# Two lookup tables to a pass and two samples to a dot product, with the dense layers moved behind the next tile, in a DLRM tower

**Profiler page.** The page is one execution under the profiler, slowest core; times in us unless marked ns, Lnnn a source line. Parts: engine busy times, 40 slices in busy tenths (PEclk is TensorE's granted clock), DMA queues, the critical chain, the costliest instruction groups (busy, mean ns, idle before and its releaser), DMA issues.

```text
span 139.1 us, 3823 instructions
## 1 busy us (share of the span) xinstructions
PE 121.6 (87%) x1612; PEld 103.6 (74%) x1612; DVE 89.6 (64%) x205; ACT 90.1 (65%) x161; POOL 61.9 (45%) x50
## 2 busy tenths in 40 slices
PE   0089999999999999999999876997999899997793
PEld 0077887668887777688888766986898789986791
DVE  3498899999999999999990364115712463136211
ACT  3198999999998898999994553224713461336121
POOL 3588787788889888988898200000000000000000
PEclk9999999999999999999999999999999999999999
DMA  2999857788767665574992100000000000000000
GB/s 63 325 388 358 276 136 230 233 269 250 261 220 226 204 240 175 207 229 129 424 363 68 42 5 0 5 0 5 5 0 0 7 5 5 0 7 5 0 0 5
DMA packets 7683, 18.66 MB, mean 134 GB/s; under 512 B 1777, under 2 KB 2801, under 8 KB 7538
## 3 DMA queue, kind: packets, MB, share of 16 engines
q1 hardware_dynamic: 6242, 15.74, 33.0%
q0 software_dynamic: 1280, 2.62, 6.2%
q10 hardware_dynamic: 144, 0.05, 0.2%
HBM read 18.41 MB, written 0.00 MB: 132 GB/s over the span
## 4 chain that ended last, share of the span: by engine, by line
PE 46%; DVE 25%; ACT 13%; issue 11%; DMA 4%; SPq 0%; ACTq 0%
DVE onehot L383 14%; PE acc_ps L518 14%; PE dots_ps L492 13%; PE acc_ps L457 7%; ACT cols L295 6%; DVE table_lo L390 6%; PE acc_ps L451 5%; PE h_ps L533 5%; DMA table_raw<-picked_tables 4%; DVE z L277 3%; ACT table_hi L295 3%; ACT distance L313 2%; PE turn_ps L472 2%; DVE z L270 1%; ACT onehot L317 1%
## 5 line engine op out<-in xcount | busy, mean ns | idle before, releaser
L249 POOL DMA_INDIRECT rows<-tbl,ids_sb x40 | 60.9, 1522 | 14.9 <-issue 11.9
L383 DVE TENSOR_SCALAR onehot<-ids_row,row_number 128x512 fp32r<-128x512 int32 x116 | 47.3, 479 | 3.8 <-DMA ids_row<-ids_picked 3.0
L451 PE MATMUL acc_ps<-onehot,table_hi 128*128 128x512 f32 x136 | 35.6, 407 | 0.4 <-ACT table_hi L295 0.4
L457 PE MATMUL acc_ps<-onehot,table_lo 128*128 128x512 f32 x136 | 34.8, 399 | 0.2 <-DVE table_lo L390 0.2
L451 PEld LDWEIGHTS acc_ps<-onehot,table_hi 128*128 128x128 f32 x136 | 26.3, 196 | 7.1 <-ACT table_hi L295 1.6
L457 PEld LDWEIGHTS acc_ps<-onehot,table_lo 128*128 128x128 f32 x136 | 25.2, 190 | 7.4 <-DVE table_lo L390 2.2
L295 ACT ACTIVATE cols<-acc_ps 128x512 f32<-128x512 f32 x20 | 22.2, 1154 | 3.7 <-PE acc_ps L457 2.9
L295 ACT ACTIVATE z<-dots_ps 25x160 f32<-25x160 f32 (+4 forms) x56 | 13.7, 257 | 14.2 <-PE dots_ps L492 13.6
L492 PE MATMUL dots_ps<-cols 128*32 128x26 f32 x1024 | 18.0, 191 | 4.6 <-issue 3.7
L492 PEld LDWEIGHTS dots_ps<-cols 128*32 128x32 f32 x1024 | 17.0, 113 | 6.0 <-issue 4.7
L518 PE MATMUL acc_ps<-z,w_sb 128*128 128x128 f32 x160 | 19.0, 277 | 2.4 <-DVE z L277 2.4
(11 more groups left out here) (26 smaller groups left out, 45.6 us busy)
## 6 DMA issues: line engine op xcount, KB each, us to landing
table_raw<-picked_tables SPq DMA_DIRECT2D x12, 512.0 KB
ids_row<-ids_picked SPq DMA_DIRECT2D x16, 256.0 KB
table_raw<-picked_tables SPq DMA_DIRECT2D x4, 640.0 KB
w_sb<-w SPq DMA_DIRECT2D x1, 1792.0 KB, 8.5
rows<-tbl,ids_sb POOLq DMA_INDIRECT x40, 4.1
w_sb<-w SPq DMA_DIRECT2D x1, 512.0 KB
dense_sb<-dense SPq DMA_DIRECT2D x1, 256.0 KB, 5.7
ids_sb<-ids ACTq DMA_DIRECT2D x1, 52.0 KB, 3.8
```

Source lines behind the costliest of these rows:

```text
L249: nc.gpsimd.indirect_dma_start(rows[:, t % GATHER_RING, n, :], None, tables[f][:, :], index).then_inc(rows_in[t][g], 16)
L383: nc.vector.tensor_scalar(onehot[:, k % 2, c, :], ids_row[:, k % IDS_RING, :], row_number[PICK_CHUNKS[k]][:, c:c + 1], None, ALU.is_equal) ...
L451: nc.tensor.matmul(acc_ps[k % 2][:], table_hi[:, k % 2, c, :], onehot[:, k % 2, c, :], start=(c == 0), stop=False)
L457: last = nc.tensor.matmul(acc_ps[k % 2][:], table_lo[:, k % 2, c, :], onehot[:, k % 2, c, :], start=False, stop=(c == PICK_CHUNKS[k] - 1))
```

**Starting point.**

| | us |
|---|---|
| median of 3 runs (lowest to highest) | 141.43 (141.07 to 141.57) |
| the profiled execution | 141.21 |
| its span in the profile | 139.1 |
| busy: PE / PEld | 121.6 / 103.6 |
| busy: DVE / ACT / POOL | 89.6 / 90.1 / 61.9 |

**Task.**

```python
e = stack([tbl_f[ids[:, f]] for f in range(26)], axis=1)       # 512 x 26 x 128
combined = concatenate([dense[:, None, :], e], axis=1)         # 512 x 27 x 128
inter = einsum('bnd,bmd->bnm', combined, combined)[:, TRIU_I, TRIU_J]
h = concatenate([dense, inter, dense], axis=1)                 # 512 x 607
h = maximum(h @ W_top1 + b_top1, 0)                            # 512
h = maximum(h @ W_top2 + b_top2, 0)                            # 256
y = h @ W_top3
```

**Modification.** The kernel after does the following.

- **Fewer picked tables.** 14 instead of 16 (12 of 1000 rows and 2 of 1250); 12 tables are gathered, in three groups of four, with 48 indirect DMAs.
- **Pairs.** Two tables share a pass. One comparison makes the one-hots of both over 1024 columns; one subtraction makes both low parts (2048 elements a partition). The pair of long tables is a pass of 2 chunks (rows from 1024 on) and one of 8; with the six short pairs there are eight passes and 232 pick matmuls instead of 272. The one-hot buffer is single and handed over chunk by chunk (`chunk_done`). The table buffers are a ring of three passes.
- **Low parts a pass ahead.** DVE makes the low part of pass p+1 behind the one-hots of pass p (`LO_AFTER`).
- **ACT at the start** turns the dense features first and rounds the first tables behind that.
- **Two samples a matmul.** `dots` loads 2x32 columns as weights and moves 2x26; only the diagonal blocks are read. There are 64 matmuls (128 instructions) a tile. Sample order is permuted on the host so that even and odd samples land apart.
- **Another layout of z**: 4 chunks instead of 5, filled in two layers that overlap; `b_top1` is a row of `w1` against a row of ones in `z`. Layer 1 has 32 instructions for `z` instead of 40, and its relu is one instruction on each engine.
- **Layers behind the next dots**: `dots(t+1)` stands before `layer1(t)` and `layer2(t)`.
- **POOL**: the ring has three tiles, so the gathers of tile 3 wait for tile 0's turns. Before `dots(0)` PE waits until groups 0 and 1 of tile 3 have landed, that is 44 of the 48 gathers; the last four wait on POOL until `dots(1)` is done.

```diff
-NUM_PICKED = 16
+NUM_PICKED = 14
+PAIRS = NUM_PICKED // 2
-IDS_RING = 6
+IDS_RING = 2
+PASS_RING = 3
-GATHER_RING = 4
+GATHER_RING = 3
+PICK_TURNS = {NP - 3: [(0, 0)], NP - 2: [(0, 1)], NP - 1: [(0, 2), (1, 0)]}
+PAUSES = {(3, 2): 1}
+LANDED_FIRST = [(3, 0), (3, 1)]
+LO_AFTER = [[0], [1, 2]] + [[p + 1] for p in range(2, NP - 1)] + [[]]
+LAYERS = [[(30, 23), (30, 19), (30, 5), (28, 1)],
+          [(8, 2), (10, 7), (15, 11), (19, 15)]]
+CHUNKS = 4
+PARTS = [(0, QUAD // 2), (QUAD // 2, QUAD)]
...
         @block.gpsimd
...
+                    if (t, g) in PAUSES:
+                        pool.wait_ge(dots_done, 2 * (PAUSES[t, g] + 1))
...
         @block.scalar
...
+            copy(cols[:, :, NODES + REPEATS.index(0)], dense_turned_ps).then_inc(dense_moved, 1)
+            split_hi(0)
+            for p in range(NP):
+                if ACT_CHUNKS[p]:
+                    measure(p)
+                if p + 1 < NP:
+                    split_hi(p + 1)
+                if ACT_CHUNKS[p]:
+                    finish_onehot(p)
+                if p >= 1:
+                    for t, g in PICK_TURNS.get(p - 1, ()):
+                        move_group(t, g)
+                    if PASSES[p - 1][4]:
+                        move_picked(PASSES[p - 1][0])
...
+            for t in range(TILES):
+                move_group(t + 2, 0)
+                if t + 1 < TILES:
+                    evacuate(t + 1, 0, 0)
+                activate1(t)
+                for g in range(2, NG):
+                    move_group(t + 2, g)
+                if t + 1 < TILES:
+                    evacuate(t + 1, 0, 2)
                 activate2(t)
...
         @block.vector
...
+                for c in range(DVE_CHUNKS[p]):
+                    used = last_use(p, c)
+                    if used:
+                        dve.wait_ge(chunk_done, used)
+                    nc.vector.tensor_scalar(onehot[:, c], ids_row[:, pair % IDS_RING],
+                                            row_number[first_row][:, c:c + 1], None,
+                                            ALU.is_equal).then_inc(onehot_ready["vector"], 1)
...
+            for p in range(NP):
+                make_onehot(p)
+                for q in LO_AFTER[p]:
+                    split_lo(q)
+                for t, g in PICK_TURNS.get(p, ()):
+                    move_group(t, g)
...
         @block.tensor
...
+                if t == 0:
+                    pe.wait_ge(first_moved, 2)
+                    for u, g in LANDED_FIRST:
+                        pe.wait_ge(rows_in[u][g], 16 * len(GROUPS[g]))
...
+                    for b in range(b0, b1):
+                        for g in range(2):
+                            first = t * P + 2 * QUAD * g + 2 * b
+                            two = cols[:, first:first + 2, :]
+                            last = nc.tensor.matmul(dots_ps[2 * QUAD * g:2 * QUAD * (g + 1), b, :, 0:NODES - 1],
+                                                    two.rearrange("d b n -> d (b n)"), two[:, :, 1:NODES],
+                                                    start=True, stop=True)
...
+            dots(0)
+            layer1_dense(0)
+            dots(1)
+            turn(2, 0)
+            turn(2, 1)
+            layer1(0, range(H1_ACT))
+            for g in range(2, NG):
+                turn(2, g)
+            layer1(0, (H1_ACT,))
+            layer2(0)
+            for t in range(1, TILES):
+                if t + 1 < TILES:
+                    dots(t + 1, between=lambda: layer3(t - 1))
+                    turn(t + 2, 0)
+                    turn(t + 2, 1)
+                layer1_dense(t)
+                if t + 1 == TILES:
+                    layer3(t - 1)
+                layer1(t, range(H1_ACT))
+                for g in range(2, NG):
+                    turn(t + 2, g)
+                layer1(t, (H1_ACT,))
+                layer2(t)
             layer3(TILES - 1)
```

More of the change, by code:

```diff
@@ L71 @@
+CHUNKS = 4
+BIAS_QUAD, BIAS_ROW = 3, P - 1
 H1, H2 = 512, 256
 K1, K2 = H1 // P, H2 // P
-FIRST_GROUPS = 2
-EARLY_GROUPS = 2
 H1_ACT = 3
+PARTS = [(0, QUAD // 2), (QUAD // 2, QUAD)]
 def pair_rows():
[L80 to L88, removed]
+    held = {}
+    for quads in LAYERS:
+        for q, (rows, c0) in enumerate(quads):
+            for k in range(CHUNKS):
+                for r in range(rows):
+                    held[QUAD * q + r, k] = (SLOT_NODE[r], c0 + k)
+    at = {}
+    for place, (i, c) in held.items():
+        if i != c:
+            at[min(i, c), max(i, c)] = place
+    assert len(at) == NODES * (NODES - 1) // 2
@@ L89, in pair_rows @@
     out = []
-    for part, chunk, i, c in places:
+    for (i, c), (part, chunk) in at.items():
         a, b = sorted((NODE_AT[i], NODE_AT[c]))
@@ L93, in pair_rows, with mover @@
     return out
[L96 to L103, removed]
+def mover(t, g):
+    return ["scalar", "scalar", "vector"][g] if t == 0 else ["scalar", "vector"][g % 2]
 def moved_count(engine, tile, group):
@@ L109, in moved_count, with pieces_of, pieces_before, build @@
                if (t, g) <= (tile, group))
-def build(nc, dense, ids, ids_picked, picked_tables, tables, w1, w2, w3, b1, b2, out):
+def pieces_of(t):
+    return PARTS if t == 0 else [(0, QUAD)]
+def pieces_before(t):
+    return sum(len(pieces_of(u)) for u in range(t))
+def build(nc, dense, ids, ids_picked, picked_tables, tables, w1, w2, w3, b2, out):
     with ExitStack() as ctx:
@@ L258, in move_turned, with move_columns, move_under @@
                  bank[:, 0:n1 - n0, :]).then_inc(turned_moved[engine], 1)
-        def move_dots(engine, wait_ge, copy, t, s, half):
-            wait_ge(dots_done, 2 * t + half + 1)
+        def move_columns(copy, t, s, samples, layer):
+            b0, b1 = samples
+            for q, (rows_of, c0) in enumerate(LAYERS[layer]):
+                src = dots_ps[QUAD * s:QUAD * s + rows_of, b0:b1, s % 2, c0 - 1:c0 - 1 + CHUNKS]
+                last = copy(z[QUAD * q:QUAD * q + rows_of, t % 2, :, QUAD * s + b0:QUAD * s + b1],
+                            src.rearrange("i b c -> i c b"))
+            return last
+        def move_under(engine, wait_ge, copy, t, i, s):
+            wait_ge(dots_done, 2 * t + (i + 1 if len(pieces_of(t)) == 2 else 2))
             if t >= 2:
@@ new lines, in measure @@
+            def measure(p):
+                pair = PASSES[p][0]
+                act.wait_ge(ids_row_in[pair % IDS_RING], 16 * (pair // IDS_RING + 1))
+                if ACT_BEFORE[p] == 0:
+                    act.wait_ge(numbers_ready, 3)
+                else:
+                    act.wait_ge(onehot_ready["scalar"], ACT_BEFORE[p])
+                nc.scalar.activation(distance[:], ids_row[:, pair % IDS_RING], ACT.Abs,
+                                     bias=minus_row[:, ACT_CHUNK:ACT_CHUNK + 1]).then_inc(distance_ready, 1)
@@ L461, in turn @@
             def turn(t, g):
+                if t >= TILES:
+                    return
                 m = t * NG + g
@@ L494, in dots, with layer1_dense @@
                                                     start=True, stop=True)
                     last.then_inc(dots_done, 1)
-                    if half == 0:
+                    if i == 0 and between:
                         between()
-            def layer1(t):
+            def layer1_dense(t):
                 if t == 0:
                     pe.wait_ge(w1_folded, 1)
-                    pe.wait_ge(picked_moved, NUM_PICKED)
-                def block(o):
-                    return acc_ps[0 if o < H1_ACT else 1][:, o * P:(o + 1) * P]
+                    pe.wait_ge(rest_moved, 2)
```

535 lines of the change are left out of this document (285 added, 250 removed).

**Outcome.** Faster: a run takes 5.5% less time than it did.

| | before | after |
|---|---|---|
| median, us (lowest to highest) | 141.5 (141.07 to 141.94) | 133.66 (132.86 to 134.64) |
| the profiled execution | 141.21 | 134.64 |
| its span | 139.1 | 132.1 |

The ratio is 0.9449 with a 95% interval of 0.937 to 0.9528.

The account below looks back on a forecast made before the run. POOL's 44th gather was taken to hold the first dots until 78.4 us; 53.2 us of rounds and tail make a span of 131.6, and 2.1 us around it 133.7, taken as 134. Range 121.5 to 140.5 us.

Parts of the forecast that it names:

- The likeliest case: Before the first dots: PE waits for the 44th gather, four gathers a pass; 130 to 136 us, chance 0.38.
- The picks: PE's pick matmuls: first at 10.5 us, full passes of 7.3 us, last pick ends at 68.1 us.
- POOL: Gathers on POOL: four a pass beside DVE, the 44th starts at 75.2 us and lands 3.1 us later.
- my reasoning on the port: Port shared by DVE and POOL: fewer, longer locks don't free it earlier, favouring three rather than four gathers a pass.
- The wait: PE ahead of the first dots: 9 us of waiting for gathers, dots starting at 78.4 us.
- Rival 1: Picks: PE binds and POOL keeps up, last gathers landing by 69 us; 124.5 us, range 121 to 129, chance 0.29.
- The clock: First dots on PE after idleness: slow start adding up to 1.7 us, counted only within rival 2.
- rival 2: POOL in the picks: three gathers a pass, the 44th landing at 83.5 us; 139 us, range 136 to 140.5, chance 0.21.
- Rounds and tail: From the start of the first dots to the end of the span: 53.2 us, against 61.7 before.
- rival 3: Dots: weight loads of the two halves don't overlap, 7.0 us a tile; 143 us, chance 0.10 together with two gathers a pass.
- A round: Rounds after the picks: 8.7 us between dots, 4.0 of dots and 0.2 of layer 3, 12.9 us instead of 15.0.
- The low parts a pass ahead: DVE in the picks: making them a pass ahead takes PE's wait for them off its path, except at the start.

Follow-up runs that it names:

- the same ACT edit: ACT rounds the first tables before copying the dense features: 134.83 us on the changed kernel; without the landing wait 126.05 us, against 129.67 without that wait alone.
- the 13 matmuls: Changed kernel with 13 matmuls of 512 columns on PE in the wait for the 44th gather: 132.81 us, against 133.89 for the changed kernel rerun.

**Why the prediction was right, and which of its steps were off.**

**The case held.** The likeliest case, POOL binding through the landing wait at four gathers a pass, is what happened, shown by the two runs of the same ACT edit (nothing with the wait, 3.6 us without). The total is right to 0.3 us, but that is in part luck. In the profiled execution the dots start 2.1 us earlier than forecast (76.3 for 78.4); against that the rounds and tail are 1.0 us longer, the low clock costs 1.6, and 0.4 more lies outside the span. That makes 134.6 on a sum of 133.7, and the median happens to lie 1.0 us below this execution.

**The picks: 72.1 instead of 68.1 us.** The passes themselves were right: from the end of pass 1 to the end of the picks 45.9 us (26.17 to 72.07), forecast 45.6; a pass 7.26, forecast 7.3. The start was mis-sized: first pick 12.3 instead of 10.5, end of pass 1 26.2 instead of 22.5. The dense features landed at 8.2 us (7.5 before the change), PE turned them until 9.3, ACT's three copies took 2.2 us (I had 2.6) and the first roundings 0.8. That makes 12.3, and the copies by themselves were not dearer than forecast. Then came a wait that the forecast didn't have: DVE's comparisons of pass 1 need the one-hot chunks of pass 0 and waited 2.37 us for PE's low products of it, so they ran from 15.3 to 20.1 us instead of 12.0 to 16.5, and PE waited 1.00 us more for the low part. It cost nothing here, since POOL was later.

**POOL: 73.4 instead of 75.2 us for the 44th gather.** Several errors against each other. The first gather began at 6.36 instead of 4.89, because its ids took 5.3 us to land where they took 3.8 (why, no run shows). In the steady passes four went through, as forecast, and five in a later one. Eight were through by 17.0 us, as forecast (16.8), for DVE had little to do until 15.3 us and gathers came every 1.25 us, which made up for the late first one. From there more went through: three beside the wide comparisons until 21.0 us, at 1.02 to 1.06 us each and not 1.28 or more, and one in each of the two subtractions, where I had one in all. Against that, DVE's last comparison ended at 65.7 instead of 61.2 us. The direction of my reasoning on the port was wrong: I had reasoned that a wider comparison holds the port longer. By the Trainium skill (SBUF — State Buffer, Who interferes with whom) the loser of the shared port waits for the whole of the instruction that holds it. Read as a total of locked time, as in the prediction, that did not give the gain either, and the gather of 7.44 us beside narrow comparisons of 0.37 us each does not agree with a wait for one instruction.

**The wait: 3.2 us instead of 9.** It follows from the two. Rival 1 was therefore much nearer than its 0.29 said: with 3.2 us less of wait the picks bind.

**The clock.** I left it out of the sum and gave it 1.7 us as a bound in rival 2. It took 2.5 us of the first dots in the profiled execution (6.48 against 3.94). Of that 1.6 reached the end of the span: from the start of the dots it is 132.1 - 76.3 = 55.8 us against 54.2, since PE then waited only 0.16 us for copies ahead of `dots(1)` and not 1.12. By the medians with and without the 13 matmuls it is 1.1. What I took as its sign, slow first picks in the kernel before, stood there with a granted clock of 1.00 in the profile of before; the dip after the change is visible in the granted clock itself.

**Rounds and tail: 54.2 us without the dip, forecast 53.2.** Dots came out at 3.94 us a tile (4.0), 64 in 2.08 or 32 ns an instruction (31), so the two column halves overlap and rival 3 falls. From the start of `dots(0)` to the end of `dots(1)` it was 12.1 us (11.5) in the run without the landing wait, as DVE's copies of half a tile take 3.8 us and not 3.6. A round was 13.3 (12.9). The copies of whole groups go at 0.28 to 0.30 us and not at 0.25, but that is not the reason: from the end of one tile's dots to the start of the next it is 8.67 us, forecast 8.7. What was too small is layer 3 between the halves of the dots, 0.53 us for 0.2. The stall called issue is gone, as assumed; the run with one sample a matmul shows it, with the low clock behind it, as what pairing saves.

**The low parts a pass ahead** I had called the removal of a wait from PE's path; it is worth 1.2 us in all. By stage, the picks end 4.2 us earlier (76.2 to 72.1), rounds and tail are 7.5 us shorter without the dip (61.7 to 54.2), and the landing wait costs 4.2. Of single parts the runs show the width of the comparisons (3.8 us), pairing (some 4) and the low parts (1.2). What fewer picked tables, the new layout of `z` and the order of layers gave by themselves was not measured.

**What to carry to other kernels.**

When a change adds a wait, first time it against the engine that feeds it, by that engine's own pace from its timeline; then try the kernel without it: here one guard cost 4.2 us and protected nothing. An edit that gains nothing may be sound and hidden, so try it again once the bound is gone (no gain and then 3.6 us). Price idleness of PE ahead of dense work at more than its length, since the clock that comes back lower is part of it.

**What the runs showed of the hardware.**

- Fourteen back-to-back comparisons of 512 columns can hold a gather to their end (7.44 us for one that takes 0.94 alone; another passed in 1.28), where in seven of 1024 they pass in 1.02. Both keep DVE as full. Why the longer ones give way was not settled.
- A gather begun just before or in a subtraction of two tables ends 0.8 to 0.9 us after it, in one case 1.2 (29.66 + 2.56 = 32.22 us, the subtraction's end 31.40).
- After 3.2 us without work PE's granted clock stood at 0.50 and 0.51 in the two traces of the changed kernel. Six of its eight executions had a mean clock of 0.974 or 0.987, two had 1.0; with 13 matmuls in the wait all four had 1.0.
- Matmuls that load 32 columns and move 26 started every 16.0 ns with two groups of output partitions in turn and every 8.4 ns with four. The stall called issue was 1.04 us with the first and up to 2.60 with the second; with half as many instructions, each twice as wide, it was gone.
